# Two of four groups of stacks fetched by the attention instead of the projection, in layers 2 and 4

### What is the reference?

```python
# layer 2 (L1): two maps, 4 x 16 heads each
q1 = (x @ Wq1).reshape(Bx, Tx, H, hs)      # also q2, k1, k2
att1 = jnp.einsum('bqhd,bkhd->bhqk', q1, k1) * scale
a1 = jax.nn.softmax(jnp.where(causal, att1, neg_inf), axis=-1)
att = a1 - lam_full[None, :, None, None] * a2
y = jnp.einsum('bhqk,bkhd->bqhd', att, v)
...
# layer 4 (L3): one map, rotated queries and keys
scores = jnp.einsum('bqhd,bkhd->bhqk', q, k) / math.sqrt(D)
probs = jax.nn.softmax(jnp.where(causal[None, None], scores, -jnp.inf), axis=-1)
out = jnp.einsum('bhqk,bkhd->bqhd', probs, v).reshape(B, T, C)
```

### What was edited?

The projections of both layers fetch groups 0 and 1 (`EARLY`). The attention's SyncE program fetches group 2 ahead of its trip of maxima 0, and group 3 ahead of its trip of maxima 1. Later groups, the ring and all other engines' programs are unchanged.

```diff
 # move_parts, run by SyncE in both projections
-    for g in range(stacks.RING):
+    for g in range(stacks.EARLY):
         b = g // stacks.groups_per_batch
         for x in range(4):
             sp.wait_ge(stored[x], 16 * (b + 1) * (per_batch // 4))
 ...
 # class Stacks
-    ROWS, GU, RING = 96, 8, 4
+    ROWS, GU, RING, EARLY = 96, 8, 4, 2
 ...
 # attend_flow, SyncE
                 def load(g):
-                    sp.wait_ge(st_done, 6 * GP * (g - RING + 1))
+                    if g >= RING:
+                        sp.wait_ge(st_done, 6 * GP * (g - RING + 1))
                     for to, src in stacks.moves(g):
                         sp.dma_start(to, src).then_inc(stack_in[g % RING], 16)
 ...
                 for g in range(NG):
+                    if stacks.EARLY + g < RING:
+                        load(stacks.EARLY + g)
                     maxima(g)
                     if g >= 1 and g - 1 + RING < NG:
                         load(g - 1 + RING)
```

### What did one profiled run look like?

The page is one execution under the profiler, slowest core; times in us unless marked ns, Lnnn a source line. Parts: engine busy times, 40 slices in busy tenths (PEclk is TensorE's granted clock), DMA queues, the critical chain, the costliest instruction groups (busy, mean ns, idle before and its releaser), DMA issues. The chain is left out here.

```text
span 1878.5 us, 24230 instructions
## 1 busy us (share of the span) xinstructions
PE 1483.6 (79%) x8555; PEld 881.1 (47%) x8568; DVE 1294.1 (69%) x2422; ACT 1036.1 (55%) x1980; POOL 215.5 (11%) x485
## 2 busy tenths in 40 slices
PE   3496557989999998797089989972899766998697
PEld 2364233435555554443074446651566433554365
DVE  5665895468988885748842356648899566774686
ACT  5374893526666666449713366631343552666796
POOL 3000000003323233000000020000000003332000
PEclk9688677979999999799599989995999887999899
DMA  5000002742323210200001000010000182620000
GB/s 104 1 7 15 1 1 88 241 135 64 84 75 90 70 37 2 95 1 0 1 16 63 13 2 1 1 36 11 1 1 1 63 192 59 98 42 2 1 18 29
DMA packets 48715, 82.66 MB, mean 44 GB/s; under 512 B 12284, under 2 KB 35580, under 8 KB 46500
## 3 DMA queue, kind: packets, MB, share of 16 engines
q1 hardware_dynamic: 27764, 58.83, 12.4%
q10 hardware_dynamic: 20064, 20.19, 3.3%
q0 software_dynamic: 768, 2.10, 0.9%
HBM read 59.56 MB, written 21.39 MB: 43 GB/s over the span
## 5 line engine op out<-in xcount | busy, mean ns | idle before, releaser
L954 ACT ACTIVATE l1a_pt<-l1a_st_ps 128x384 f32<-128x384 f32 (+1 forms) x384 | 179.1, 531 | 115.9 <-PE l1a_st_ps L859 114.1
L1028 DVE TENSOR_REDUCE l1a_top<-l1a_s_ps 128x2 f32<-128x768 f32 (+3 forms) x256 | 199.7, 819 | 37.4 <-PE l1a_s_ps L839 33.6
L803 POOL TENSOR_SCALAR_AFFINE_SELECT l1a_pt<-l1a_pt 128x256 f32<-128x256 f32 x256 | 101.3, 409 | 483.5 <-ACT l1a_pt L954 483.5
L954 ACT ACTIVATE l3a_pt<-l3a_st_ps 128x384 f32<-128x384 f32 (+1 forms) x192 | 90.2, 535 | 61.3 <-PE l3a_st_ps L859 60.0
L859 PE MATMUL l1a_st_ps<-l_qs,l_ks 98*128 98x512 bf16 (+3 forms) x512 | 114.2, 304 | 11.2 <-ACT l1a_pt L954 10.1
L833 PE MATMUL l1a_s_ps<-l_ks,l_qs 96*128 96x384 bf16 (+3 forms) x512 | 110.3, 320 | 12.2 <-PEq L211 5.1
L1028 DVE TENSOR_REDUCE l3a_top<-l3a_s_ps 128x2 f32<-128x768 f32 (+3 forms) x128 | 99.4, 820 | 26.0 <-PE l3a_s_ps L839 25.8
L874 PE MATMUL l1a_o_ps<-l1a_pt,l_v 128*32 128x512 f32 (+3 forms) x1024 | 82.8, 442 | 5.1 <-DVE l1a_o L1062 5.1
L1527 DVE CUSTOM_DVE_ANT_0 l2a_probs<-l2a_s_ps,bias_table 128x512 f32<-128x512 f32 (+3 forms) x128 | 56.1, 487 | 38.6 <-PE l2a_s_ps L1399 38.2
L833 PE MATMUL l3a_s_ps<-l_ks,l_qs 96*128 96x384 bf16 (+3 forms) x256 | 53.9, 314 | 26.9 <-PEq L411 22.1
L1485 ACT ACTIVATE l2a_probs<-l2a_probs,l2a_top 128x512 f32<-128x512 f32 (+3 forms) x128 | 70.0, 550 | 0.6 <-DVE l2a_top L1527 0.6
(11 more groups left out here) (492 smaller groups left out, 3612.0 us busy)
## 6 DMA issues: line engine op xcount, KB each, us to landing
l_ks<-k SPq DMA_DIRECT2D x192, 64.0 KB, 2.2
l_qs<-q SPq DMA_DIRECT2D x192, 64.0 KB, 2.2
q<-l1p_parts ACTq DMA_DIRECT2D x16, 384.0 KB, 3.6
k<-l1p_parts ACTq DMA_DIRECT2D x16, 384.0 KB, 2.9
l_ks<-k SPq DMA_DIRECT2D x48, 128.0 KB, 5.2
l_qs<-q SPq DMA_DIRECT2D x48, 128.0 KB, 7.6
q<-l3p_parts ACTq DMA_DIRECT2D x8, 384.0 KB, 4.0
k<-l3p_parts ACTq DMA_DIRECT2D x8, 384.0 KB, 5.2
```

Source lines behind the costliest of these rows:

```text
L803: pool.affine_select(out=tiles, in_=tiles, compare_op=ALU.is_ge, fill=0.0, base=0, pattern=[[0, 2], [1, P]], channel_multiplier=-1).then_i ...
L954: act.activation(pt[:, p % NB, i % 2, lo:hi], st_ps[:, n % 3, 0:hi - lo], ACT.Exp).then_inc(exped, 1)
L1028: ins = dve.tensor_reduce(col[:, :, qb], s_ps[:, slot:slot + 2, lo:hi], AX.X, ALU.max, negate=True)
```

### What were the times without the change?

| what | before |
|---|---|
| median of 3 executions | 1886.21 us (1882.55 to 1886.4) |
| profiled execution, own time | 1880.41 us |
| profiled execution, span | 1878.5 us |
| TensorE / VectorE / ScalarE busy | 79% / 69% / 55% of the span |
| layer 2's attention begins, by the trace | 400.0 us |
| layer 4's attention begins, by the trace | 1561.1 us |
| bytes read from and written to DRAM | 59.56 MB, 21.39 MB |

### What was predicted before the run?

Both projections were taken as bounded, where the change acts, by a ScalarE and VectorE chain over four staging buffers, whose stores share DMA engines with SyncE's fetches. Terms -11 - 2 + 1 = -12 us gave 1874 us, between 1868 and 1881.

### What happened to the run time?

Run time stayed within half a per cent, down by 0.44%.

| what | before | after |
|---|---|---|
| median of 6 executions each, side by side | 1885.45 us (1882.55 to 1888.12) | 1876.90 us (1874.97 to 1878.31) |
| profiled execution, own time | 1880.41 us | 1875.94 us |
| profiled execution, span | 1878.5 us | 1873.9 us |
| TensorE / VectorE / ScalarE busy | 79% / 69% / 55% | 80% / 69% / 55% |
| bytes read from and written to DRAM | 59.56 MB, 21.39 MB | 59.56 MB, 21.39 MB |

The kernel became faster: the ratio is 0.9956, with a 95% interval of 0.9943 to 0.9969, or 8.55 us by the medians. The same bytes move. By the stage boundaries in the traces, layer 4's projection shrank from 92.6 to 83.9 us, layer 2's from 101.6 to 101.2. A stage begins here when all engines are released; the 1561.1 us given earlier for layer 4's attention is SyncE's last wait, 0.4 us ahead of that.

What follows compares the result with a forecast made beforehand.

Steps and rivals of the forecast that it cites:

- Layer 4's wait: End of layer 4's projection: ScalarE's 11.23 us wait for a store nearly all goes without groups 2 and 3, about -11 us.
- Layer 2's stores: Layer 2's projection, 360 to 386 us: store waits of 4.4 + 2.5 us mostly become waits for TensorE, -2 us.
- The attentions' start: Moved fetches fit where SyncE is idle, but may hold up layer 2's lambda vectors at its attention's start: +0 to 2 us.
- The sum: Whole kernel: -11 - 2 + 1 = -12 us, giving 1874 us; chance of faster 0.90.
- The danger named beforehand: Both attentions: trips queue 5 to 10 us per start, layer 4's stores stay slow; about 1895 us, chance of slower 0.03.

### Why was the prediction right, and which terms were too large?

The main cause, as the runs show it: in layer 4's projection the fetches of groups 2 and 3, 3 MB in 24 DMAs, held up ScalarE's store of 384 KB, and ScalarE had to wait for that store before it could round its next tile into the same staging buffer. In the trace of before that store took 16.5 us to land, and ScalarE and the end of the projection waited 11.23 us for it; after the change the wait was 0.19 us. By the packets in that trace of before, the store began to move 6.9 us after its issue, when 1.99 of the 2.10 MB of fetches issued ahead of it had moved; from then on it moved about one packet for each of the fetches still under way (last section). With the change made in layer 4 alone the kernel took 1877.20 us (ratio to before 0.9950, 0.9931 to 0.9968), in layer 2 alone 1883.96 (0.9991, 0.9971 to 1.0011). With the whole change and just those 3 MB copied once more in layer 4's projection it took 1885.72 us (1.0001, 0.9988 to 1.0015), as before; with the same 24 copies cut to an eighth of their bytes there was no wait, and one execution took 1875.40 us.

Stores and fetches are issued by different engines, on different queues. The Trainium skill (DMA: Bandwidth & Descriptors, section on issuing engines and queues) says that DMAs of all issuing engines run on the same 16 DMA engines and interleave; the trace agrees: in 1541.6 to 1551.6 us of the trace of before, with TensorE idle and ScalarE waiting from 1544.2 us on, the 16 engines were busy throughout (the last two columns: share 1.05, the sum of the packets' times, and 182 GB/s):

```profile
1541.60:1551.60 10.00, 0.00 (x0) 0.00 (x0) 3.47 (x6) 1.67 (x3) 0.00 (x0) 0.51 1.05 182
```

Point by point:

- **Layer 4's wait, predicted -11 us.** Right in place and mechanism: 11.23 us became 0.19. The projection as a whole shrank by 8.7 us, mainly since the wait for an earlier store was 5.30 us in the profiled execution after and 3.31 in that of before. That earlier store stands behind the fetches of groups 0 and 1, which the change leaves alone; in the seven traces (before, after and five variants) its wait is 3.2 to 6.2 us, and why it varies stays open.
- **Layer 2's stores, predicted -2 us.** Too large: the projection took 101.2 us after 101.6, and over all seven traces 100.4 to 101.2 us where layer 2 was changed, 101.6 and 101.7 where it was not. The waits did go (6.9 to 2.2 us between 360 and 386 us), but ScalarE's waits there were hardly on the path. TensorE was: with four PSUM buffers ahead of ScalarE it ran on. Between 330 and 392 us of the trace of before it was busy for 60.9 of 62 us, and its weight loads and matmuls, which overlap, waited for no other engine but for this (total us, times, longest):

```profile
PEld l1p_v_ps L346 <- ACT l_v L288: 3.0, 3, 1.7
PE l1p_v_ps L346 <- ACT l_v L288: 1.1, 2, 0.9
```

  In the same stretch after the change these waits were 2.1 and 1.0 us.

- **The attentions' start, predicted +1 us.** The fear was that the moved fetches hold up what the attentions fetch at their start. In layer 2 they cost nothing: its attention took 365.4 us in both traces. The lambda vectors, which ScalarE fetches there, were first used 11.9 us into the attention both times (411.89 after 400.0, 410.39 after 398.5), since VectorE had row maxima to take until then. In layer 4 SyncE was done in time: group 2's twelve issues were over 5.8 us after the attention's begin, and group 3's ended 8 us ahead of the next trip (in which SyncE writes the maxima to DRAM and reads them back). But the attention itself was 2.4 us longer (177.8 for 175.4), and whether that is the change's cost stays open. Over the seven traces it took 177.4 to 180.0 us in the four where it fetched both groups itself, and 174.9 to 176.4 us in the three where it fetched one or none. From its second trip to its end it took 143.7 to 143.8 us in all seven, so the difference lies before that; there, 20 to 25 us after the begin, TensorE's granted clock was 0.50 in those four and 0.54, 0.66 and 0.91 in the other three. The clock in this stage also differs between executions of the same instructions (last section), and there is one trace of each kernel.
- **The sum, predicted -12 us and 1874 us.** Measured -8.55 us and 1876.90. Of the difference some 2 us are the projection of layer 4 (8.7 for 11) and some 1.5 us that of layer 2 (0.4 for 2); whether the +1 was spent is open.
- **The two traces differ by less, 4.6 us of span.** The projections gave 9.1 us, and 1.1 us was there before layer 2; 0.4 was lost between the two layers, and layer 4's attention was 2.4 us longer and what follows it 2.8 (144.4 for 141.6). The attention's 2.4 may be the change's, as said. What follows it varies by more than 2.8 between traces: it took 140.3 to 144.4 us in the seven, 143.3 with layer 2 changed alone and 140.3 with the bytes copied back.
- **The danger named beforehand, that trips of the maxima queue behind the moved fetches and cost 5 to 10 us at each start,** did not come: the second trip in layer 2 started 1.4 us later in its stage than before, and the stage was no longer for it.

### What carries over to other kernels?

A prefetch that is off the critical path can still delay a store whose buffer someone waits for; look at the landing times of stores that share the DMA engines with a burst of loads, and move the burst to a stage whose loads have slack. What held the store up here was the loads issued ahead of it, and behind those its own small packets; a store issued ahead of the burst, or one with larger packets, was not tried. A wait that disappears is worth its length only where no other engine sets the pace: in layer 4 most of it was gained, in layer 2 TensorE paced the stage and it was not. When two traces are compared stage by stage, a stage that the change doesn't touch shows how far one execution lies from another: here 4 us after the last attention alone.

### What did the runs show of the hardware that I had not expected?

A store can land behind fetches that were issued after it. Of the trace of before, the store issued at 1538.85 us landed at 1555.3, some 13 us after the last fetch was issued; that fetch, the slowest of the projections, took 13.0 us to land, and so landed first; 384 KB with nothing in the way landed in 2.5 us. The DMA queues of that trace show how (q1 carries SyncE's fetches, q10 ScalarE's stores: after the change, with SyncE silent, only q10 moves data; packets, MB, their time as a share of 16 engines), from 1539.2 to 1545.2 us,

```profile
q1 hardware_dynamic: 238, 0.98, 105.1%
q10 hardware_dynamic: 4, 0.00, 0.3%
```

and from 1546 to 1553 us:

```profile
q1 hardware_dynamic: 263, 1.07, 74.0%
q10 hardware_dynamic: 281, 0.29, 28.6%
```

First the store moved nothing for 6.9 us, until 1.99 MB of the 2.10 MB of fetches issued ahead of it had moved. The other traces with fetches of 128 KB ahead of this store show the same: 5.1 us and 1.95 of 2.10 MB with the bytes copied back, 7.3 us and 2.18 of 2.23 MB with layer 2 changed alone, 3.9 us and 1.52 of 1.57 MB with three groups fetched early. Then both queues moved about as many packets, but the fetches' packets had 4.1 KB on the mean and the store's 1.0 KB, so the store got a fifth of the bytes. The Trainium skill (DMA: Bandwidth & Descriptors, section on queues, rings and completion order) says that a DMA engine takes packets of the queues that have work in turn. The second stretch agrees, if the profile counts packets as the page does (263 and 281); the first does not, as ScalarE's queue had a store issued and moved 4 packets against 238. Why the store's turn came so late no run here tells.

TensorE's clock at the start of layer 4's attention differs between executions of the same instructions. Its granted clock in the first 20 us of that stage (columns as in the profile: stretch, length, busy time of TensorE, its weight loads, VectorE, ScalarE and GpSimd, clock, DMA share, GB/s), in the trace of before,

```profile
1561.50:1581.50 20.00, 14.89 (x86) 7.30 (x87) 18.53 (x27) 1.28 (x1) 10.93 (x16) 0.84 0.06 15
```

after,

```profile
1551.70:1571.70 20.00, 17.97 (x76) 8.88 (x77) 16.71 (x24) 1.28 (x1) 10.95 (x16) 0.50 0.62 93
```

and with layer 2 changed alone, where TensorE waited 20.6 us for this stage to begin (22.1 in the trace of before, 10.7 after):

```profile
1565.00:1585.00 20.00, 17.93 (x76) 8.90 (x77) 16.68 (x24) 1.28 (x1) 10.93 (x16) 0.50 0.05 14
```

0.50 is the lower of the two levels, 1.2 GHz, for the whole stretch; in the trace of before the clock was at 2.4 GHz for a part of it. With 0.50 the first trip came at 18.7 us, with 0.84 at 16.2; with 0.67, in the traces with three groups fetched early and with the bytes copied back, at 17.4. The Trainium skill (TensorE: Matmul & The Clock Gate, part 1) says that how many matmuls of a kernel run slow at its start differs from run to run; the traces show the like at the start of a stage inside a kernel.
